# Expert stage of an SSM, attention and MoE block: up-projection with W1 as the stationary operand, one expert staged per tile by ScalarE

### What does this kernel compute?

```python
h2 = rmsnorm(x, ln2_w)
top1 = argmax(h2 @ Wr + br, axis=-1)
u = einsum('td,edf->tef', h2, W1) + b1        # E=8, D=128, 2*HID=512
u1, u2 = u[..., :HID], u[..., HID:]           # HID=256
act = u1 * sigmoid(u2)
y = (einsum('teh,ehd->ted', act, W2) + b2)[top1]
out = layernorm(x_before_ffn + x + y)
```

### What was edited?

W1 arrives with b1 as four extra columns per expert, in one SBUF tensor `w_all`. For each tile ScalarE reads the tile's expert number into a register and copies that expert's 516 columns into one of four slots, `w_1`, at fixed addresses. The up-projection becomes four products, each with 128 columns of W1 as stationary operand and the transposed tokens moving, so that the result has the hidden features on the partitions; the transposes of the hidden state and their copies are dropped. The bias of the second half is the bias operand of Sigmoid, that of the first half is the scalar of the product on VectorE, each in two instructions of 128 columns. The scaling by `ln2` moves into the copy of the transposed tokens. b2 keeps its matmul. TensorE reads the expert number just ahead of the down-projection.

```diff
-        hidT = carve[:, 1280:1792].rearrange("p (n d) -> p n d", d=HID)
-        w_1 = probs[:, 0:2].rearrange("p n j t -> p (n j t)").rearrange("p (e f) -> p e f", e=E)
+        w_all = spent[:, 0:E * UP].rearrange("p (e f) -> p e f", f=UP)
+        w_1 = resid[:].rearrange("p t d -> p (t d)")[:, 0:SLOTS * UP].rearrange("p (n f) -> p n f", f=UP)
...
             def tile_step(k, j, it):
                 i = j % 2
+                need(act, hid_ready, k - 1)
+                fetch(k + 2, (j + 2) % SLOTS)
                 act.wait_ge(up_ready, k + 1)
-                need(act, hid_ready, k - 1)
-                nc.scalar.activation(sig[:, i, :], PU[i][:, HID:], ACT.Sigmoid).then_inc(sig_ready, 1)
-                if not isinstance(k, int) or k >= 1:
-                    turned(k - 1, (j - 1) % 2)
+                for f in range(HB):
+                    ins = nc.scalar.activation(sig[:, i, P * f:P * f + P], PU[i][:, P * (HB + f):P * (HB + f) + P], ACT.Sigmoid,
+                                               bias=w_1[:, j % SLOTS, 2 * HID + HB + f:2 * HID + HB + f + 1])
+                ins.then_inc(sig_ready, 1)
                 turn_at(k + 2, j % 2)
-            def turned(k, i):
-                act.wait_ge(hid_turned, k + 1)
-                need(act, y_ready, k - 1)
-                nc.scalar.activation(hidT[:, i, :], PH[i][:, 0:HID], ACT.Copy).then_inc(hidT_ready, 1)
+            def fetch(k, n):
+                e = act.value_load(tile_expert[0:1, bass.ds(k, 1)], min_val=0, max_val=E - 1)
+                nc.scalar.activation(w_1[:, n, :], w_all[:, bass.ds(e, 1), :].squeeze(1), ACT.Copy).then_inc(w1_staged, 1)
...
-                nc.scalar.activation(xT[:, i, :], PX[i][:, 0:P], ACT.Copy).then_inc(xT_ready, 1)
-            nc.scalar.activation(w_1.rearrange("p e f -> p (e f)"), w_1.rearrange("p e f -> p (e f)"), ACT.Copy,
-                                 scale=ln2_col).then_inc(w1_scaled, 1)
+                nc.scalar.activation(xT[:, i, :], PX[i][:, 0:P], ACT.Copy, scale=ln2_col[:]).then_inc(xT_ready, 1)
...
-                need(dve, hid_turned, k - 1)
-                v.tensor_tensor(hid[:, i, :], PU[i][:, 0:HID], sig[:, i, :], ALU.mult).then_inc(hid_ready, 1)
+                need(dve, y_ready, k - 1)
+                for f in range(HB):
+                    span = slice(P * f, P * f + P)
+                    ins = v.scalar_tensor_tensor(hid[:, i, span], PU[i][:, span], w_1[:, j % SLOTS, 2 * HID + f:2 * HID + f + 1], sig[:, i, span],
+                                                 ALU.add, ALU.mult)
+                ins.then_inc(hid_ready, 1)
...
-            def up(k, j, e):
+            def up(k, j, it):
                 pe.wait_ge(xT_ready, k + 1)
+                pe.wait_ge(w1_staged, k + 1)
                 need(pe, hid_ready, k - 1)
-                mm(PU[j % 2], xT[:, j % 2, :], w_1[:, bass.ds(e, 1), :].squeeze(1), start=True, stop=False)
-                mm(PU[j % 2], ones_bf[:], bias[:, bass.ds(e, 1), 0:2 * HID].squeeze(1), start=False, stop=True).then_inc(up_ready, 1)
-            def turn_hidden(k, j):
-                pe.wait_ge(hid_ready, k + 1)
-                need(pe, hidT_ready, k - 1)
-                for f in range(2):
-                    ins = nc.tensor.transpose(PH[j % 2][:, P * f:P * f + P], hid[:, j % 2, P * f:P * f + P], idm[:])
-                ins.then_inc(hid_turned, 1)
-            def down(k, j, e):
-                pe.wait_ge(hidT_ready, k + 1)
+                for f in reversed(range(2 * HB)):
+                    span = slice(P * f, P * f + P)
+                    ins = mm(PU[j % 2][:, span], w_1[:, j % SLOTS, span], xT[:, j % 2, :], start=True, stop=True)
+                ins.then_inc(up_ready, 1)
+            def down(k, j):
+                pe.wait_ge(hid_ready, k + 1)
                 need(pe, z_ready, k - 1)
+                e = expert(k)
                 y = PY[j % 2][:, 0:D]
-                for f in range(2):
-                    mm(y, hidT[:, j % 2, P * f:P * f + P], w_2[:, bass.ds(e, 1), f, :].squeeze(1), start=f == 0, stop=False)
-                mm(y, ones_bf[:], bias[:, bass.ds(e, 1), 2 * HID:].squeeze(1), start=False, stop=True).then_inc(y_ready, 1)
+                for f in range(HB):
+                    mm(y, hid[:, j % 2, P * f:P * f + P], w_2[:, bass.ds(e, 1), f, :].squeeze(1), start=f == 0, stop=False)
+                mm(y, ones_bf[:], bias[:, bass.ds(e, 1), :].squeeze(1), start=False, stop=True).then_inc(y_ready, 1)
...
-                experts = {0: expert(k0)}
...
-                    up(k, j, experts[j])
+                    up(k, j, it)
-                        turn_hidden(k - 1, (j - 1) % RING)
...
-                        down(k - 2, (j - 2) % RING, experts[j - 2])
+                        down(k - 2, (j - 2) % RING)
                     turn(k + 2, (j + 2) % RING, it + (j + 2) // RING)
```

More of the change, by code:

```diff
@@ L62 @@
 RING = 8
+SLOTS = 4
 GROUP = 4
@@ L65 @@
 ROW = 2 * D + 4
-BIAS = 2 * HID + D
+BIAS = D
+UP = 2 * HID + 2 * HID // P
+HB = HID // P
 assert TILES % RING == 0
@@ L186, in fillings, with block_kernel @@
     return where
-def block_kernel(nc, uT, first_in, second_in, fold_in, turned_in, late_in, W1, b1, W2, b2, out):
+def block_kernel(nc, uT, first_in, second_in, fold_in, turned_in, late_in, W1b, W2, b2, out):
     with ExitStack() as ctx:
@@ L327, in block_kernel @@
         x_number = x_in[:, :, 2 * D:2 * D + 1]
-        w_1 = probs[:, 0:2].rearrange("p n j t -> p (n j t)").rearrange("p (e f) -> p e f", e=E)
-        w_2 = probs[:, 2].rearrange("p j t -> p (j t)").rearrange("p (e k d) -> p e k d", e=E, k=2)
-        late_probs = probs[:, 3].rearrange("p j t -> p (j t)")
-        z = late_probs[:, 0:RING * D].rearrange("p (n d) -> p n d", d=D)
+        spent = probs[:].rearrange("p n j t -> p (n j t)")
+        w_2 = spent[:, E * UP:E * UP + E * HID].rearrange("p (e k d) -> p e k d", e=E, k=HB)
+        w_all = spent[:, 0:E * UP].rearrange("p (e f) -> p e f", f=UP)
+        w_1 = resid[:].rearrange("p t d -> p (t d)")[:, 0:SLOTS * UP].rearrange("p (n f) -> p n f", f=UP)
+        z = spent[:, E * UP + E * HID:E * UP + E * HID + RING * D].rearrange("p (n d) -> p n d", d=D)
         z_out = carve[:, 1984:1984 + RING * D].rearrange("p (n d) -> p n d", d=D)
@@ L340, in block_kernel @@
         M = [ctx.enter_context(nc.psum_tensor(f"misc{i}", [P, CH], F32)) for i in range(2)]
-        PX, PU, PH, PY = M, [S2[0][:, i, :] for i in range(2)], [S2[1][:, i, :] for i in range(2)], O
+        PX, PU, PY = M, [S2[0][:, i, :] for i in range(2)], O
         first_loaded = sem("first_loaded")
@@ L357, in block_kernel @@
         moe_loaded = sem("moe_loaded")
-        w1_scaled = sem("w1_scaled")
+        w1_staged = sem("w1_staged")
         zeroed = sem("zeroed")
@@ L402, in block_kernel @@
         hid_ready = sem("hid_ready")
-        hid_turned = sem("hid_turned")
-        hidT_ready = sem("hidT_ready")
         y_ready = sem("y_ready")
@@ L441, in over_tiles @@
                     step(it * RING + j, j, it)
-        LATE_DMAS = 3
+        LATE_DMAS = 2
         block = ctx.enter_context(nc.Block())
@@ L506, in _ @@
                 load_u(0, c)
-            for dst, src in ((late, late_in), (bias_in[:, 0:2 * HID], b1), (bias_in[:, 2 * HID:], b2)):
+            for dst, src in ((late, late_in), (bias_in, b2)):
                 sp.dma_start(dst[:], src).then_inc(late_loaded, 16)
@@ L527, in _ @@
             sp.wait_ge(probs_used, B * NU + PROBS)
-            sp.dma_start(w_1, W1.rearrange("e p f -> p e f")).then_inc(moe_loaded, 16)
+            sp.dma_start(w_all, W1b.rearrange("e p f -> p e f")).then_inc(moe_loaded, 16)
             sp.dma_start(w_2, W2.rearrange("e (k p) d -> p e k d", p=P)).then_inc(moe_loaded, 16)
@@ L734, in turn_at @@
                 act.wait_ge(x_turned, k + 1)
-                nc.scalar.activation(xT[:, i, :], PX[i][:, 0:P], ACT.Copy).then_inc(xT_ready, 1)
-            act.wait_ge(moe_loaded, 16 * 2)
-            nc.scalar.activation(w_1.rearrange("p e f -> p (e f)"), w_1.rearrange("p e f -> p (e f)"), ACT.Copy,
-                                 scale=ln2_col).then_inc(w1_scaled, 1)
+                nc.scalar.activation(xT[:, i, :], PX[i][:, 0:P], ACT.Copy, scale=ln2_col[:]).then_inc(xT_ready, 1)
             fill(act, range(1, E, 2))
             act.wait_ge(table_ready, 1)
+            act.wait_ge(moe_loaded, 16 * 2)
+            act.wait_ge(x2_kept, B * NC)
+            for k in range(2):
+                fetch(k, k)
             turn_at(0, 0)
@@ L744, in _ @@
             over_tiles(act, tile_step)
-            turned(TILES - 1, (TILES - 1) % 2)
         @block.vector
@@ L810, in late_constants @@
                 dve.wait_ge(late_loaded, 16 * LATE_DMAS)
-                link(v.tensor_tensor(bias_in[:, 2 * HID:], bias_in[:, 2 * HID:], bo_b[0:E, :], ALU.subtract))
+                link(v.tensor_tensor(bias_in[:], bias_in[:], bo_b[0:E, :], ALU.subtract))
                 link(v.tensor_copy(bias_split[:, 0, :], bias_in[:]))
```

(29 more changed lines are left out.)

### What did one profiled run look like?

One profiled execution on the slowest core, in us unless ns is written; L12 is line 12 of the kernel. 1 busy time (PEld: TensorE's weight loads), 2 busy tenths in 40 slices (PEclk: granted clock), 3 DMA queues, 4 the chain that ended last, 5 costly groups with the idle time before them and its releaser, 6 DMA issues. The chain is left out here.

```text
span 595.9 us, 11646 instructions
## 1 busy us (share of the span) xinstructions
PE 464.7 (78%) x3206; PEld 222.8 (37%) x3213; DVE 374.2 (63%) x1239; ACT 338.2 (57%) x464; POOL 184.4 (31%) x239
## 2 busy tenths in 40 slices
PE   4623786899989879998987998989995149999960
PEld 1412342344335324433533433433332126655540
DVE  7575474768766687865867785531153815767781
ACT  3200654758866676885775786769893224443430
POOL 3000431201363331335341226342115200344354
PEclk9766797989999999998999998779997559999995
DMA  3003121421031202113112102121003542232311
GB/s 115 18 0 104 62 64 64 147 82 51 27 101 60 90 29 79 51 39 112 59 53 70 54 27 80 70 74 36 1 1 104 197 127 56 77 95 80 89 54 35
DMA packets 28253, 40.73 MB, mean 68 GB/s; under 512 B 3176, under 2 KB 15656, under 8 KB 28208
## 3 DMA queue, kind: packets, MB, share of 16 engines
q1 hardware_dynamic: 24144, 32.03, 17.1%
q0 software_dynamic: 2816, 6.89, 3.5%
q10 hardware_dynamic: 1248, 1.29, 0.7%
HBM read 24.60 MB, written 15.57 MB: 67 GB/s over the span
## 5 line engine op out<-in xcount | busy, mean ns | idle before, releaser
L684 ACT ACTIVATE probs<-scores 128x1024 f32<-128x1024 f32 (+1 forms) x320 | 278.5, 941 | 109.5 <-PE scores L1219 108.1
L1238 PE MATMUL outputs<-probs,v_pad 128*32 128x512 f32 (+3 forms) x1536 | 165.3, 519 | 17.9 <-POOL probs L611 13.9
L1219 PE MATMUL scores<-qT,kT 64*128 64x512 f32 (+3 forms) x768 | 136.7, 417 | 26.6 <-ACT probs L684 15.2
L611 POOL TENSOR_SCALAR_AFFINE_SELECT probs<-probs 128x512 f32<-128x512 f32 x128 | 83.7, 667 | 236.7 <-ACT probs L684 236.5
L1219 PEld LDWEIGHTS scores<-qT,kT 64*128 64x128 f32 x768 | 65.6, 192 | 135.1 <-ACT probs L684 93.5
L649 POOL DMA_INDIRECT out<-oT,number_out x40 | 38.8, 969 | 72.9 <-DVE oT L1086 63.8
L1238 PEld LDWEIGHTS outputs<-probs,v_pad 128*32 128x32 f32 x1536 | 34.5, 111 | 64.5 <-issue 30.0
L980 DVE STREAM_TRANSPOSE oT<-outputs 128x512 f32<-128x512 f32 x32 | 22.5, 707 | 47.2 <-PE outputs L1238 43.9
L1289 PE MATMUL scores<-probs,oT 128*128 x80 | 45.7, 654 | 1.0 <-ACT oT L735 0.5
L583 POOL DMA_INDIRECT xs_rows<-routed,slot x32 | 33.6, 1050 | 16.4 <-DVE slot L937 7.9
L722 ACT ACTIVATE oT<-scores 128x256 f32<-128x256 f32 x40 | 15.4, 384 | 38.2 <-PE scores L1290 32.5
(11 more groups left out here) (180 smaller groups left out, 604.3 us busy)
## 6 DMA issues: line engine op xcount, KB each, us to landing
qT<-q_spill SPq DMA_DIRECT2D x128, 64.0 KB
stage<-xs_rows SPq DMA_DIRECT2D x42, 130.0 KB, 2.0
q_spill<-q_parts SPq DMA_DIRECT2D x16, 256.0 KB, 3.0
kT<-k_spill SPq DMA_DIRECT2D x64, 64.0 KB
stage<-in_uT SPq DMA_DIRECT2D x8, 256.0 KB, 5.0
k_spill<-k_parts SPq DMA_DIRECT2D x32, 64.0 KB
probs<-in_W SPq DMA_DIRECT2D x1, 2048.0 KB, 11.0
xs_rows<-zero_rows SPq DMA_DIRECT2D x1, 1300.0 KB, 12.7
```

Source lines behind the costliest of these rows:

```text
L611: nc.gpsimd.affine_select(out=pr, in_=pr, pattern=[[0, GH], [1, P]], compare_op=ALU.is_ge, fill=0.0, base=0, channel_multiplier=-1).then_i ...
L684: nc.scalar.activation(dst, S2[n % 2][:, :, 0:w], ACT.Exp, scale=float(HD) ** -0.5).then_inc(scores_read, 1)
L1219: ins = mm(S2[n % 2][:, m, at:at + w], kT[rows, g, P * i:P * i + P], qT[rows, pair, g, CH * (c + 1) - w:CH * (c + 1)], start=True, stop=Tr ...
L1238: ins = mm(O[unit["out"] % 2][32 * j:32 * j + 32, CH - w:CH], v_pad[:, i, g, :], probs[:, u % PROBS, j, at:at + w], start=unit["first"], s ...
```

### How fast was the old version?

| | before |
|---|---|
| time, median of 3 runs | 597.22 us |
| profiled execution's own time | 597.69 us |
| span of the profiled execution | 595.9 us |
| granted TensorE clock, mean | 0.898 |
| busy: TensorE, VectorE, ScalarE, GpSimd | 464.7, 374.2, 338.2, 184.4 us |
| busy from 490 to 570 us: TensorE, VectorE, ScalarE, GpSimd | 75.5, 54.3, 34.1, 26.5 us |
| first matmul of the expert stage's tiles, last one | 483.6 us, 576.4 us |

### Faster or slower?

The edit saved 2.7% of the run time.

| | before | after |
|---|---|---|
| time, median | 597.30 us (4 runs) | 580.27 us (4 runs, 580.06 to 581.87) |
| profiled execution's own time, span | 597.69, 595.9 us | 580.45, 578.7 us |
| first token transpose of the expert stage | 483.55 us | 480.60 us |
| last down-projection bias, end | 576.66 us | 560.04 us |
| expert stage, between those two | 93.11 us | 79.44 us |

The ratio is 0.9725, 95% interval 0.969 to 0.976. The 17.2 us between the two spans split into 13.7 us in the expert stage, 3.0 us before it and 0.6 us behind it.

A forecast was written before the change was run, and what follows sets the result against it. TensorE was taken to pace the expert stage: 0.43 us a tile removed, 0.11 us added, 0.1 to 0.15 us given back, so 40 times 0.2, or 8 us less: 589.5 us, range 582.5 to 599.

The forecast's parts named there:

- TensorE sets the pace: Expert stage, 40 tiles: TensorE's instructions follow one another without a gap, 2.07 us from one tile's up-projection to the next.
- Neither ScalarE nor VectorE exceeds 1.75 us a tile: Expert stage after the change: ScalarE about 1.5 us and VectorE 1.6 us a tile, both below TensorE's 1.75 us but close.
- Four products cost 0.11 us more than now: Up-projection on TensorE: four 128-column products need about 1.06 us of weight loads, against 0.95 us before the change.
- 0.1 to 0.15 us given back: Expert stage: waits between engines and the register read return this much per tile, leaving 1.96 us instead of 2.16 us.
- The scaling of W1 removed gives nothing: Kernel start: the scaling ran beside VectorE's counting chain and the scatters, so dropping it saves no time.
- The rival, ScalarE's chain at 2.4 us a tile: Expert stage: ScalarE's in-order chain, 1.5 us of work, stretched by waits, giving 607 us; slower by over 1%: chance 0.15.

### Why was the prediction wrong?

It said 589.5 us with a range down to 582.5 us; the kernel takes 580.27 us. The direction and the main mechanism held; the gain, 17 us and not 8 us, was outside the range. What failed is the sum: it priced the four products of the new up-projection at 0.11 us more than the old one where they cost 0 to 0.04 us, it priced the slow first tiles like the others, and it had no term for the start of the kernel.

**The main cause.** TensorE has less to do for each of the 40 tiles: the up-projection's bias matmul and the two transposes of the hidden state are gone. They were 0.44 us of the 1.91 us of a bare tile, one of the first tiles at full clock, where TensorE goes from one product to the next. With only these taken out of the kernel before, together with the copy of the transposed hidden state, and nothing else of the change made, the expert stage fell from 93.11 us to 80.89 us; the full change brings it to 79.44 us. That is 12.2 of the 13.7 us that the stage gained. As a whole that reduced kernel took 585.08 us against 598.71 us.

**"TensorE sets the pace": held in the main.** Taking 12 us of ScalarE's work (the copies of W1 into the slots) out of a window of 52 us shortened the 24 middle tiles by 0.7 us and the stage by 1.6 us, and the time stayed where it was, 581.35 us. Taking two of three Newton steps out of VectorE's normalization shortened the stage by 1.7 us. But TensorE is no longer alone: in the last two tiles of the stage it waits 1.49 and 0.96 us for VectorE, which is behind by then, and before the change these two tiles had a single wait for VectorE, of 0.35 us.

**"Neither ScalarE nor VectorE exceeds 1.75 us a tile": missed for VectorE.** ScalarE was busy for 1.46 us a tile in the 24 middle tiles, as said (about 1.5 us). VectorE was busy for 1.79 us, where 1.6 us was said. The growth was right (0.16 us, forecast as 0.14 us), the level was not: the 1.4 us before the change were an average over a stretch that includes tiles ahead of the first normalization, and in the middle rounds it was 1.63 us already.

**"Four products cost 0.11 us more than now": the mis-sized term.** The prediction took the span of four weight loads, 0.53 us, twice, and compared it with a time from start to start. Such a span holds the overlap with the neighbours at its ends, which isn't paid again: the eight loads of the new up-projection span 0.98 us, and the products behind them follow after 0.90 us. From start to start the four products with W1 stationary take 0.90 us, and the single one with 512 moving columns took 0.86 us in the bare tile: 0.04 us more. In tiles of the later rounds both take 0.95 us. The net saving of a bare tile was 0.40 us (1.91 to 1.52 us, rounded) and not 0.32 us, and so it was in a tile of the later rounds (2.07 to 1.67 us). By moving columns alone no more was to be expected: 512 columns took 0.86 us in one product before, and four times 128 are 512 again. The Trainium skill, "TensorE: Matmul & The Clock Gate", section "LDWEIGHTS (loading the stationary operand)", gives a load's time as its columns divided by 1.2, in ns, which is 107 ns for 128 columns. The trace is near that, with eight loads in 0.90 us, 112 ns each from start to start; it doesn't show that the loads set this pace, since a quarter of one of the two 512-column records of before is 107 ns as well.

**"0.1 to 0.15 us given back": held in size.** From the first to the last of the 40 tiles the pace went from 2.15 to 1.85 us a tile, 0.30 us less, so 0.10 us of the 0.40 us came back. The prediction spread it evenly over the tiles, and that it was not. The first eight intervals between tiles gained 4.3 us and the 24 middle ones 8.3 us, which is 0.35 us a tile; the last seven lost 1.0 us, since TensorE waits for VectorE in the last two tiles. What else takes it back stays open beyond the 1.6 and 1.7 us that the two removals are worth.

**Left out of the sum: the stage's ramp.** The first tiles run while the granted clock is still about 0.50 (0.50 from 483.5 to 490 us before, 0.52 from 480.6 to 486 us after), one of its two levels of 1.2 and 2.4 GHz, and every record there is long: the old up-projection's pair took 2.07 us. From the first token transpose to the first down-projection bias the stage went from 9.10 to 7.08 us, 2.0 us less. It was 7.00 us with only the bias matmul, the transposes and their copy taken out of the kernel before. The prediction priced all 40 tiles at the later pace.

**Left out of the sum: the start of the kernel.** The prediction read the diff for the expert stage only. Dropping b1 from the bf16 bias tensor also cuts the clear at the head of VectorE's first chain from 2.19 to 0.48 us, and the chain was 3.0 us ahead at 39 us. With the tensor wide again in the changed kernel (640 columns an expert and not 128, its long clear, split and load with it), the chain was back at its old place and the time was 584.84 us, against 580.27 and 579.86 us for the changed kernel. The profiles have 3.0 us of the gain ahead of the stage. That this figure comes out so near the 3.0 us at 39 us is partly luck: the start of the stage spreads over 4.7 us among four kernels that all have the narrow tensor. In the mean of four profiles each, the narrow tensor's stage begins 3.2 us earlier. The exact worth is open between 2 and 5 us.

**"The scaling of W1 removed gives nothing": not contradicted.** With the scaling gone but the bias tensor wide again, the stage began at 482.40 us, within the scatter of the 483.55 us before.

Together: behind the ramp the stage gained 11.7 us where 8 us were predicted, 3.7 us more, of which the mis-sized term, 0.08 us on each of 39 intervals between tiles, is about 3 us; the ramp gave 2.0 us, the part ahead of the stage 3.0 us and the part behind it 0.6 us, which makes 17.2 us between the spans, to rounding. The prediction had put these last three at nothing.

**The rival, ScalarE's chain at 2.4 us a tile: did not happen.** The copy of an expert's W1 into its slot took 0.63 us, and in the rounds ScalarE mostly stood idle for 0.2 to 0.4 us ahead of it, about once a round for 0.7 us, waiting for nothing that the profile shows; even so the chain fitted into the tile.

### What carries over to other kernels?

Choose the operand that stays so that a product comes out in the layout that the next one takes; it is the transposes and the bias matmul saved that pay, and in float32, four products with 128 stationary and 128 moving columns cost TensorE about as much (0.90 us) as one with 512 moving columns (0.86 us). Price TensorE's work from start to start in a gapless stretch, not from the span of a group, and price a ramp at its own clock. Read the load of the other engines in the rounds that set the pace, and not as an average over the stage: VectorE had 1.63 us a tile there and not 1.4 us. One profile on each side does not show what 3 us at the start of a kernel are worth at its end, when the part between scatters by more. When a diff shrinks a tensor, look at every place that touches it, its clears and loads at the start above all: those are a few lines away from the part that the change is about, and they can stand alone at the head of a chain.

### What did the runs show of the hardware?

A clear on GpSimd held up an instruction of VectorE as long as it ran. While GpSimd cleared 128 x 2560 values (2.23 us), a VectorE instruction that adds a constant to two columns and otherwise took 0.14 us took 1.96 us and ended 0.02 us after the clear. Not every pair does so: VectorE's own clears ran beside GpSimd's in the same trace, four short ones of 0.07 to 0.17 us while GpSimd cleared 128 x 1024 values. The Trainium skill, "SBUF — State Buffer", section "Who interferes with whom", says that VectorE in one of its two-port modes contends with GpSimd for a shared pair of ports, that whoever issues first has it for the whole instruction while the other fully blocks, and that `tensor_scalar`, the instruction held up here, can enter these modes. This trace agrees as to the blocking; the mode itself it doesn't show. Moving a clear from VectorE to GpSimd therefore brought VectorE's first scan forward by only 0.3 us, and the time was 597.73 against 598.36 us.

A VectorE busy share of 94% did not make it the engine to relieve: with 3.65 us of 48.75 us of its work gone in a window of 52 us (two of the three Newton steps of the last layer norm left out), the tiles came 3% faster, 1.85 against 1.91 us. TensorE was busy for 92% of the same window.
